# The additive mask of the maxima's scores: one product of 128 output partitions, or two of 64

**Profiler page.** The page is one execution under the profiler, slowest core; times in us unless marked ns, Lnnn a source line. Parts: engine busy times, 40 slices in busy tenths (PEclk is TensorE's granted clock), DMA queues, the critical chain, the costliest instruction groups (busy, mean ns, idle before and its releaser), DMA issues. The chain is left out here.

```text
span 1892.5 us, 58040 instructions
## 1 busy us (share of the span) xinstructions
PE 1697.1 (90%) x21541; PEld 1209.7 (64%) x21893; DVE 1530.9 (81%) x3289; ACT 1045.0 (55%) x2081; POOL 904.8 (48%) x828
## 2 busy tenths in 40 slices
PE   2679999999999999999999999999999999999985
PEld 1456666666666666666666666666666666666654
DVE  3768888888888888888888888888888898888853
ACT  0346655555655555565555566555556555656633
POOL 4334555445455545455544545554544554454433
PEclk9789999999999999999999999999999999999988
DMA  2332223333223333322333322233322233333220
GB/s 61 90 92 62 77 71 101 102 103 80 76 70 83 102 102 93 89 62 75 94 102 103 81 78 77 75 102 102 103 74 75 70 91 102 103 89 78 64 57 23
DMA packets 265072, 157.69 MB, mean 83 GB/s; under 512 B 16034, under 2 KB 264611, under 8 KB 264868
## 3 DMA queue, kind: packets, MB, share of 16 engines
q1 hardware_dynamic: 264868, 154.47, 30.3%
HBM read 35.40 MB, written 16.78 MB: 28 GB/s over the span
## 5 line engine op out<-in xcount | busy, mean ns | idle before, releaser
L566 ACT ACTIVATE prob<-bank_s 128x512 f32<-128x512 f32 x512 | 305.1, 596 | 129.1 <-PE bank_s L987 125.9
L411 POOL TENSOR_TENSOR parts<-rest,parts 128x512 bf16<-128x512 f32 x128 | 150.4, 1175 | 397.0 <-ACT parts L508 397.0
L987 PE MATMUL bank_s<-q_st,k_st 99*128 99x64 bf16 (+1 forms) x4096 | 207.1, 194 | 52.7 <-issue 30.5
L447 ACT ACTIVATE v_own<-bank_p 128x256 f32<-128x256 f32 x128 | 48.4, 378 | 357.2 <-PE bank_p L907 357.2
L987 PEld LDWEIGHTS bank_s<-q_st,k_st 99*128 99x128 bf16 (+1 forms) x4096 | 188.3, 100 | 78.1 <-issue 25.1
L670 DVE TENSOR_REDUCE smax<-bank_s 128x4 f32<-128x512 f32 x256 | 172.0, 685 | 10.3 <-PE bank_s L965 10.3
L670 DVE TENSOR_REDUCE smax<-bank_o 128x4 f32<-128x512 f32 x256 | 171.3, 686 | 3.2 <-PE bank_o L965 3.2
L401 POOL TENSOR_SCALAR x_in<-x_in,mv,rstd 128x256 f32<-128x256 f32 x128 | 170.0, 1337 | 5.8 <-POOL rstd L393 5.8
L419 POOL TENSOR_TENSOR xT_lo<-xT,xT_hi 128x512 fp32r<-128x512 f32 x64 | 81.6, 1276 | 178.6 <-DVE xT_hi L747 178.6
L658 DVE TENSOR_REDUCE rms_v<-sq 128x32 f32<-128x512 f32 x128 | 145.8, 1139 | 7.8 <-ACT sq L458 4.6
L684 DVE STREAM_TRANSPOSE o_tok<-bank_o 128x512 f32<-128x512 f32 x128 | 90.7, 708 | 67.1 <-PE bank_o L1007 67.1
(11 more groups left out here) (128 smaller groups left out, 4381.5 us busy)
## 6 DMA issues: line engine op xcount, KB each, us to landing
q_st<-parts SPq DMA_DIRECT2D x384, 128.0 KB, 2.5
k_st<-parts SPq DMA_DIRECT2D x384, 128.0 KB, 2.5
x_in<-x SPq DMA_DIRECT2D x32, 512.0 KB, 3.7
x<-x SPq DMA_DIRECT2D x32, 512.0 KB, 3.5
out<-x SPq DMA_DIRECT2D x32, 512.0 KB, 2.9
q_st<-neg_p SPq DMA_DIRECT2D x96, 16.0 KB, 2.1
xT<-wqkT SPq DMA_DIRECT2D x1, 512.0 KB
w_v<-wvT SPq DMA_DIRECT2D x1, 256.0 KB
```

Of the source, the lines that this page charges most:

```text
L411: nc.gpsimd.tensor_tensor(parts[:, 2, :, P * t:P * t + P], rest[t % 2][:, :, :], parts[:, 1, :, P * t:P * t + P], ALU.subtract)\
L566: nc.scalar.activation(prob[n % 3][:, :, :].rearrange("p h q -> p (h q)"), bank_s[n % 2][:, :], ACT.Exp).then_inc(prob_ready, 1)
L987: last = nc.tensor.matmul(dst[P - (hi - lo):P, WINDOW * j:WINDOW * j + WINDOW], k[0:ROWS, h, lo:hi], q[0:ROWS, h, WINDOW * i:hi], start=Fa ...
```

**Old kernel.**

- time, median of 3: 1895.16 us (1891.69 to 1896.71)
- profiled execution, its own time: 1894.5 us
- its span: 1892.5 us
- granted TensorE clock, mean: 0.983
- PE (TensorE products) busy: 1697.1 us, 90%
- PEld (TensorE weight loads) busy: 1209.7 us, 64%
- DVE (VectorE) busy: 1530.9 us, 81%
- ACT (ScalarE) busy: 1045.0 us, 55%
- POOL (GpSimd) busy: 904.8 us, 48%
- DVE idle ahead of the maxima of the banks `bank_s` / `bank_o`, until PE: 10.3 / 3.2 us

**Reference program.**

```python
q = rmsnorm(proj(wq_w, wq_b), qn_w); k = rmsnorm(proj(wk_w, wk_b), kn_w); v = proj(wv_w, wv_b)
allowed = (i[None, :] <= i[:, None]) & (i[:, None] - i[None, :] < WINDOW)      # WINDOW = 64
scores = jnp.einsum('bhqd,bhkd->bhqk', q, k) * scale
scores = jnp.where(allowed[None, None], scores, -jnp.inf)
attn = jax.nn.softmax(scores, axis=-1)
out = jnp.einsum('bhqk,bhkd->bhqd', attn, v)
...
x = x + _L0_attn_ref(_layernorm(x, axis=-1), ...)
x = x + _L0_ffn_ref(_layernorm(x, axis=-1), ...)
```

**Change tried.** The one product that writes the mask to all 128 partitions of the bank becomes two, each for 64 partitions, with 64 columns of the identity as weights and all 512 columns of the mask streamed by each. The banks, the waits and the eight score products stay.

```diff
@@ -954,9 +954,11 @@
                         pe.wait_ge(kvr_ready, count)
                 else:
                     pe.wait_ge(max_ready, s.after(BANKS, n - 3))
-                nc.tensor.matmul(dst[:, :], ident_b[:, :],
-                                 mask_a[min(t, 1)][:, :, :].rearrange("p h k -> p (h k)"),
-                                 start=True, stop=False, skip_group_check=True)
+                for half in range(2):
+                    rows = slice(WINDOW * half, WINDOW * half + WINDOW)
+                    nc.tensor.matmul(dst[rows, :], ident_b[:, rows],
+                                     mask_a[min(t, 1)][:, :, :].rearrange("p h k -> p (h k)"),
+                                     start=True, stop=False, skip_group_check=True)
                 for j in range(4):
                     for half in range(2):
                         h, i = 4 * c + j, 2 * t + half
```

**After the run.** The edit saved 1.5% of the run time.

| | before | after |
|---|---|---|
| time, median | 1895.93 us (4 runs, 1891.69 to 1899.99) | 1867.32 us (4 runs, 1865.41 to 1868.33) |
| ratio after / before, 95% interval | | 0.9847 [0.9827, 0.9867] |
| span of the profiled execution | 1892.5 us | 1866.5 us |
| PE busy | 1697.1 us, 90% | 1687.2 us, 90% |
| DVE busy | 1530.9 us, 81% | 1512.1 us, 81% |

The kernel became 28.6 us faster, where 11 were forecast. The sign was right, the size was not.

What follows compares the result with a forecast made beforehand. VectorE was taken to pace the score stage, so only its idle time ahead of the maxima could be won: about 11 of 13.5 us, 1895 - 11 = 1884 us, with a range of 1866 to 1897.

Steps and rivals of the forecast that it cites:

- The two halves run side by side, and the change of shape goes: Mask products in the score stage: halves overlap, streaming about 0.23 us plus some 0.02; shape changes vanish in ten of sixteen banks.
- TensorE is freed of 1 to 2 us per sequence: TensorE in the stage making scores for the maxima: cheaper masks free 1 to 2 us per sequence.
- VectorE paces the stage, so little of this reaches the end: Score stage: the transposes wait for VectorE's last maxima, to 937.04 us; projections would make room at 936.88; faster TensorE only waits.
- What can be won is VectorE's shown idle time, 13.5 us, of which 11 go: VectorE's idle time ahead of the maxima: 10.3 us for two banks, 3.2 for two others; about 11 us should go.
- hardly a gap: VectorE in the score stage: said to reduce bank after bank almost without idle time between.
- The way to a slower kernel: the halves stream one after the other (1981 us): Mask halves in sequence: 0.23 us more per mask, 2.7 x 32 = 86 us in all; chance of slower 0.14.

**Why the prediction missed the size.**

The main cause of the outcome: mask and scores now have one shape on TensorE, a bank costs it 0.45 us in place of 0.66, and VectorE, through whose list of operations the stage of the maxima runs, hardly waits for banks any more. The stage, from VectorE's first `kact` operation of a sequence (the normalisation of the feed-forward part's input, shortly ahead of the maxima) to TensorE's transposes of the maxima, became 26.0 us shorter over 31 sequences (624.3 to 598.3 us), and the spans of the two profiled executions differ by 26.0. With the mask in two products of the old shape, all 128 partitions and half the columns each, the kernel took 1897.42 us against 1895.43: it is the shape, not the number of products.

**The two halves run side by side, and the change of shape goes.** Right. The mask was forecast at about 0.25 us and measured at 0.22 to 0.24; the scores got shorter as well, from 0.34 to 0.23, since their change back to the full shape goes too. By the Trainium skill, page "TensorEngine Tiling (Array Packing)", section Tiling Modes, changing the mode drains the engine; the trace agrees, by about 0.1 us on either side.

**TensorE is freed of 1 to 2 us per sequence.** The upper end of it. The last projection product of the stage started 19.84 us behind `kact` before (936.65 - 916.81) and 17.84 after (919.77 - 901.93): 2.0 us. The two starts of `kact`, before and after:

```profile
916.81 3.00 DVE L640 TENSOR_SCALAR kact<-x,mv,rstd 128x256 f32<-128x256 f32 x4 [0.81 <-POOL rstd L428]
```

```profile
901.93 3.01 DVE L640 TENSOR_SCALAR kact<-x,mv,rstd 128x256 f32<-128x256 f32 x4 [0.81 <-POOL rstd L428]
```

**VectorE paces the stage, so little of this reaches the end.** Half right. VectorE's maxima were the last thing that the transposes waited for, but only by 0.2 us: the transposes started 20.28 us behind `kact`, and TensorE alone would have been there at 20.07. And VectorE's own pace was in part TensorE's: before the change seven of its sixteen maxima (banks 2, 3, 4, 6, 7, 8 and 9) started 0.02 us behind TensorE's semaphore update, after it one did. After the change VectorE does pace the stage. With its second cast of `xk_hi` (an activation of the feed-forward part) moved to where it takes 0.4 us and not 1.28, the kernel after fell from 1867.32 to 1832.62 us, with TensorE's work unchanged. With the change made for six of the sixteen banks alone (2 to 7), the stage was as short as with all of them (596.4 us against 598.3).

**What can be won is VectorE's shown idle time, 13.5 us, of which 11 go.** This is the step that failed: it took the shown idle time for all that VectorE could win, and the 11 us were too small by about 2.5 times. The shown idle time fell by only 7 us, while the stage lost 26. I had read "hardly a gap" off the idle brackets. VectorE's maxima are recorded with 0.68 us and start 0.60 us apart when they run freely, so a wait of up to 0.08 us is invisible, and a shown one is short by as much. By distances between starts, 0.96 us went away in a sequence from the middle of the kernel: 0.70 ahead of or between maxima, of which 0.27 had been shown; 0.12 at the second cast; 0.14 spread over reductions and other operations, whose cause was not isolated.

**VectorE's second cast.** The prediction had not seen that it is held in the stage before. GpSimd's addition began at 933.03, the cast at 933.21, and it lasted 1.39 us; after, they began at 917.26 and 917.53, and it lasted 1.28. The rows of before:

```profile
933.03 1.27 POOL L356 TENSOR_TENSOR xr<-xr,rest 128x512 f32<-128x512 f32 x1
```

```profile
929.41 0.42 DVE L755 CAST xk_hi<-gate 128x512 fp32r<-128x512 f32 x1
...
933.21 1.39 DVE L755 CAST xk_hi<-gate 128x512 fp32r<-128x512 f32 x1
```

Counted from `kact`, the addition moved forward by 0.89 us and the cast by 0.80, so the collision stayed. With the cast out of the way in both kernels the same change of the mask was worth 51.0 us (1883.64 against 1832.62). By the Trainium skill, page "SBUF — State Buffer", section Who interferes with whom, whichever of the two issues first holds the shared ports for its whole instruction; the trace agrees, since with the projection product for `v` put one bank later the cast began 0.17 us ahead of the addition and took 0.50 us, the addition 1.47 in place of 1.27, and the kernel after took 1846.14 us.

**The way to a slower kernel: the halves stream one after the other (1981 us).** It did not occur; two products of 512 columns within 0.22 us exclude it.

My first explanation of the gain fell as well. The `v` product, three ScalarE copies behind it and GpSimd's additions had moved forward by the same 0.9 us as the stage, and I took them for the chain that sets it. With the `v` product one bank later the time fell to 1846.14 us, where this theory wanted 1881; one bank earlier it rose to 1890.63, where it wanted 1853. What this chain decides is when the additions begin, and so which cast is held.

A little was given back. The last but one period of the kernel, in which the last projections are made, went from 57.4 to 59.4 us, and its mean granted clock from 0.97 to 0.94. From 1775 to 1790 us, around the end of that period, the clock after was 0.73, and TensorE was busy 8.6 of the 15 us. Whether the clock's fall is due to its emptier list was not tested. And with the change in banks 2 to 7 alone the kernel took 1858.12 us, 9 less than with all, mostly by fewer waits for the rows of the maxima (4.3 us in place of 10.1) and a shorter end (the same period took 55.7 us, at a clock of 1.00); the cause of that is open. So some 10 us of these times hang on things outside the stage that no run here isolated.

**What to carry to other kernels.**

Where small products in column halves are accumulated onto a full-width one, give the full-width one their shape: its halves run side by side, and two changes of shape go. To price a faster producer, compare the distances between the consumer's starts with the distance of free-running ones, and do not sum up the shown idle times. Where the trace has the semaphores' updates, a start 0.02 us behind the update is a wait, whatever the idle column says. Before trusting that two engines' work is independent, look for an instruction whose duration differs from that of its twin (here 0.42 and 1.39 us for the same cast): it may be held by another engine, and any shift upstream can change which of them goes first.

**What the runs showed of the hardware that was not expected.**

- Two products of 512 columns for 64 output partitions each took as long as one of the full array: 0.22 us, against 0.23 for a full-width projection product of 512 columns.
- The change between a full-width bf16 mask and 64-wide products cost about 0.1 us in each direction.
- VectorE's operations start up to 0.08 us ahead of the recorded end of the one before (maxima of 0.68 us, 0.60 apart), so a wait of up to 0.08 us shows no idle time.
- A cast of VectorE from SBUF to SBUF (0.41 us alone) lasted 1.28 to 1.53 us when a GpSimd addition had begun 0.03 to 0.27 us ahead of it; begun 0.17 us ahead of the addition, it lasted 0.50 and the addition 1.47 in place of 1.27.
